# SiLU by one ScalarE function in a routed expert block, and its table of tiles built in three pieces

**Trace summary.** The page is one execution under the profiler, slowest core; times in us unless marked ns, Lnnn a source line. Parts: engine busy times, 40 slices in busy tenths (PEclk is TensorE's granted clock), DMA queues, the critical chain, the costliest instruction groups (busy, mean ns, idle before and its releaser), DMA issues.

```text
span 491.8 us, 9852 instructions
## 1 busy us (share of the span) xinstructions
PE 446.8 (91%) x3161; PEld 315.6 (64%) x3161; DVE 389.9 (79%) x1139; ACT 267.1 (54%) x504; POOL 268.2 (55%) x361
## 2 busy tenths in 40 slices
PE   5599989898998999998879899999999999999950
PEld 4378767677776767676555667667666676666720
DVE  7488888999999889997867778787787777876661
ACT  2779787878888797656423333334333343333310
POOL 5665273678776858866454004454544545546353
PEclk9599999999999999999989999999999999999985
DMA  7059995313131311211014606556465564631294
GB/s 208 1 185 390 400 406 195 102 47 130 63 88 38 100 71 36 77 33 47 18 39 136 216 1 222 164 202 202 168 220 169 200 209 160 222 108 38 86 321 133
DMA packets 33379, 71.93 MB, mean 146 GB/s; under 512 B 5168, under 2 KB 16688, under 8 KB 33328
## 3 DMA queue, kind: packets, MB, share of 16 engines
q1 hardware_dynamic: 27744, 60.69, 35.7%
q0 software_dynamic: 4864, 10.27, 6.3%
q10 hardware_dynamic: 720, 0.34, 0.4%
HBM read 38.16 MB, written 33.11 MB: 145 GB/s over the span
## 4 chain that ended last, share of the span: by engine, by line
PE 51%; DVE 17%; issue 16%; POOL 10%; ACT 3%; DMA 1%; POOLq 0%; ACTq 0%; DVEq 0%
PE bank L1384 15%; PE bank L1399 9%; POOL yscr L636 8%; PE bank L1265 7%; PE bank L1289 4%; DVE mx L940 3%; PE bank L1276 3%; PE bank L1202 2%; PE bank L1267 2%; PE bank L1360 2%; PE bank L1412 1%; POOL x L643 1%; DVE prob L944 1%; PE bank L1221 1%; PE bank L1321 1%
## 5 line engine op out<-in xcount | busy, mean ns | idle before, releaser
L636 POOL DMA_INDIRECT yscr<-yrow,goes x88 | 84.2, 957 | 113.1 <-DVE yrow L1128 93.0
L1384 PE MATMUL bank<-jhi,wbuf 128*128 128x512 f32 (+1 forms) x264 | 106.1, 442 | 1.4 <-DVE hg L1115 1.4
L1109 DVE SCALAR_TENSOR_TENSOR tg<-tg,bank 128x512 f32<-128x512 f32 (+1 forms) x90 | 61.0, 678 | 45.2 <-ACT tg L797 45.2
L797 ACT ACTIVATE tg<-bank 128x512 f32<-128x512 f32 (+1 forms) x90 | 53.7, 596 | 49.6 <-PE bank L1384 43.8
L1265 PE MATMUL bank<-kquad,qexp 128*128 128x256 f32 x256 | 75.0, 389 | 0.7 <-DVE prob L944 0.7
L628 POOL DMA_INDIRECT xscr<-xrow,rows_to x64 | 63.4, 990 | 21.3 <-issue 15.3
L1115 DVE TENSOR_TENSOR hg<-tg,bank 128x512 f32<-128x512 f32 (+1 forms) x90 | 61.7, 686 | 3.1
L803 ACT COPY ysb<-bank 128x512 f32<-128x512 f32 x30 | 17.6, 586 | 81.9 <-PE bank L1399 81.9
L1399 PE MATMUL bank<-hg,wdbuf 128*128 128x512 f32 x132 | 60.3, 592 | 0.0
L1384 PEld LDWEIGHTS bank<-jhi,wbuf 128*128 128x128 f32 (+1 forms) x264 | 47.4, 180 | 17.4 <-issue 5.3
L1265 PEld LDWEIGHTS bank<-kquad,qexp 128*128 128x128 f32 x256 | 41.3, 195 | 24.7 <-issue 16.6
(11 more groups left out here) (198 smaller groups left out, 823.4 us busy)
## 6 DMA issues: line engine op xcount, KB each, us to landing
wbuf<-wscr SPq DMA_DIRECT2D x22, 704.0 KB, 4.1
xscr<-xrow SPq DMA_DIRECT2D x28, 548.0 KB, 7.9
xbuf<-xscr SPq DMA_DIRECT2D x22, 274.0 KB, 3.7
wscr<-wbuf SPq DMA_DIRECT2D x7, 704.0 KB, 4.0
wdbuf<-in_wd SPq DMA_DIRECT2D x22, 192.0 KB, 4.3
kquad<-yscr SPq DMA_DIRECT2D x16, 256.0 KB, 3.8
raw<-in_wraw SPq DMA_DIRECT2D x8, 352.0 KB, 6.6
xg<-in_x SPq DMA_DIRECT2D x8, 256.0 KB, 6.1
```

Of the source, the lines that this page charges most:

```text
L636: gp.indirect_dma_start(out=yscr, out_offset=bass.IndirectOffsetOnAxis(ap=goes[:, j, k:k + 1].bitcast(U32), axis=0), in_=yrow[:, j % NYR, ...
L797: act.activation(tg[0:w, n % 2], bank[n % 2][0:w, :], ACT.Tanh, scale=0.5).then_inc(t_ok, 1)
L1109: dve.scalar_tensor_tensor(ag[0:w, n % 2], tg[0:w, n % 2], 1.0, bank[n % 2][0:w, :], ALU.add, ALU.mult).then_inc(a_ok, 1)
L1384: last = pe.matmul(bank[bk_][0:w, :], wt[:, off + o:off + o + w], xx[:, i % NXS], start=k == 0, stop=k == 2)
```

**Timings so far.**

| | before |
|---|---|
| three timed runs | 495.26, 495.78, 495.79 us (median 495.78) |
| profiled execution, its own time | 493.53 us |
| profiled execution, span | 491.8 us |
| TensorE matmul busy | 446.8 us (91%) |
| VectorE busy | 389.9 us (79%) |
| ScalarE busy | 267.1 us (54%) |
| GpSimd busy | 268.2 us (55%) |
| mean granted TensorE clock | 0.967 |

**Computes.**

```python
def _expert(h, g, u, d):
    return einsum('...i,hi->...h', silu(h @ g.T) * (h @ u.T), d)   # hidden width 352

out = _expert(x, sg, su, sd)                       # shared
probs = softmax(x @ wr.T + rb)                     # 7 experts
scores, idx = top_k(probs, 2); scores = scores / scores.sum(-1)
for e in range(7):
    out = out + w[..., e:e+1] * _expert(x, rg[e], ru[e], rd[e])   # w: scores put at idx
x = x + tanh(g_ffn) * out                          # x here is layernormed before _expert
```

**Patch.** The activation becomes `Silu` where it was `Tanh` of half the gate; VectorE's product `(tanh + 1) * gate` goes, and the factor 0.5 leaves the gate scalar (`htg` is now a view of `tgate`). `places` of a group comes ahead of its `expert_weights`. The table of tiles becomes three functions, called at steps LAST + 1, LAST + 2 and LAST + 3, each ahead of a slot. TensorE's `counts` comes behind the slot of its step. The first tile's weights are fetched once the first ten of the table's eighteen steps are done.

```diff
-        TAB = 18
+        WTAB, TAB = 10, 18
...
             def load_weights(j):
-                if j >= NWB:
+                if j == 0:
+                    sp.wait_ge(tab_ok, WTAB)
+                elif j >= NWB:
                     sp.wait_ge(y_ps, NFRONT + j - NWB + 1)
...
+            load_weights(0)
             sp.wait_ge(tab_ok, TAB)
-            load_weights(0)
             sp.wait_ge(scattered, 16 * 2 * NT * NG)
...
-                act.activation(tg[0:w, n % 2], bank[n % 2][0:w, :], ACT.Tanh, scale=0.5).then_inc(t_ok, 1)
+                act.activation(tg[0:w, n % 2], bank[n % 2][0:w, :], ACT.Silu).then_inc(t_ok, 1)
...
-                dve.tensor_scalar(htg[:], tgate[:, 1:2], 0.5, None, ALU.mult).then_inc(tbo_ok, 1)
...
-            def table():
+            def table_of_experts():
...
+            def table_of_tiles():
...
+            def table_of_rows():
...
                 dve.wait_ge(t_ok, n + 1)
-                dve.scalar_tensor_tensor(ag[0:w, n % 2], tg[0:w, n % 2], 1.0, bank[n % 2][0:w, :],
-                                         ALU.add, ALU.mult).then_inc(a_ok, 1)
-                dve.wait_ge(a_ok, n + 1)
                 dve.wait_ge(u_ps, n + 1)
...
-                dve.tensor_tensor(hg[0:w, n % HS], ag[0:w, n % 2], bank[2 + n % 2][0:w, :],
+                dve.tensor_tensor(hg[0:w, n % HS], tg[0:w, n % 2], bank[2 + n % 2][0:w, :],
                                   ALU.mult).then_inc(h_ok, 1)
...
-            for t in range(FIRST, LAST + 2):
+            for t in range(FIRST, LAST + 4):
...
                 for g in router_at(t, PLACE_AT, LAST_PLACE_AT):
+                    places(g)
                     expert_weights(g)
-                    places(g)
-                    if g == NG - 1:
-                        table()
                 if t == SLOT_AT - 1:
                     job_lo(0)
+                if t == LAST + 1:
+                    table_of_experts()
+                if t == LAST + 2:
+                    table_of_tiles()
+                if t == LAST + 3:
+                    table_of_rows()
                 for k in slots_at(t - 1):
                     slot(k)
-            for k in range(LAST - SLOT_AT, 3 * NJOB + 3):
+            for k in range(LAST + 2 - SLOT_AT, 3 * NJOB + 3):
...
-                if t == LAST:
-                    counts()
                 if t == SLOT_AT - 1:
                     job_transposes(0)
                 for k in slots_at(t):
                     slot(k)
+                if t == LAST:
+                    counts()
```

More of the change, by code:

```diff
@@ L129, in gated_block @@
         tgate = sb("tgate", [P, 2])
-        htg = sb("htg", [P, 1])
+        htg = tgate[:, 1:2]
         wr_sb = sb("wr_sb", [P, 8])
@@ L227, in gated_block @@
         tg = sb("tg", [P, 2, T])
-        ag = tg
         hg = sb("hg", [P, HS, T])
@@ L343, in gated_block @@
         t_ok = sem("t_ok")
-        a_ok = sem("a_ok")
         h_ok = sem("h_ok")
@@ L1019, in expert_weights @@
                 dve.wait_ge(w_ok, 6 * g + 3)
-                dve.scalar_tensor_tensor(xrow[:, g, :, WCOL:WCOL + E], lpick[:, :, 0:E], htg[:, 0:1],
+                dve.scalar_tensor_tensor(xrow[:, g, :, WCOL:WCOL + E], lpick[:, :, 0:E], htg,
                                          lrec[:].unsqueeze(2).broadcast_to([P, NT, E]),
@@ L1119, in finish @@
                 dve.wait_ge(yT_ps, i + 1)
-                dve.scalar_tensor_tensor(fin[:, g], bank[6][:].rearrange("p (m d) -> p m d", m=NT), htg[:, 0:1],
+                dve.scalar_tensor_tensor(fin[:, g], bank[6][:].rearrange("p (m d) -> p m d", m=NT), htg,
                                          x2[:, g], ALU.mult, ALU.add).then_inc(fin_ok, 1)
```

**Outcome.** Faster: a run takes 1.2% less time than it did.

| | before | after |
|---|---|---|
| timed runs beside each other, median of four | 495.52 us | 489.57 us (487.14 to 489.96) |
| ratio, 95% interval | | 0.9877 (0.9854 to 0.9900) |
| the same on a second occasion, median | 496.57 us | 488.56 us (488.26 to 489.10) |
| ratio, 95% interval | | 0.9849 (0.9825 to 0.9873) |
| profiled execution, its own time | 493.53 us | 489.96 us |

The change made the kernel faster by 5.95 us the first time and by 8.01 us the second. The two profiled executions lie only 3.6 us apart, as the one before ran 2.0 us under the median of 495.52 and the one after 0.4 us above that of 489.57; so the traces are compared here by stages and not by their ends. Slots are counted from 0.

The account below looks back on a forecast made before the run. TensorE was taken to bound most of the expert stage, with time to be had at 235 to 262 us. 1.4 + 2.9 + 1.6 + 0.85 - 1.2 + 0.7, about 6.2 us, gave 489.6 us, range 486.8 to 493.2.

Parts of the forecast that it names:

- what lies beside a full TensorE: Expert stage, 300 to 340 us: VectorE's product, 678 ns per chunk, runs beside the matmuls, so removing it there buys nothing.
- the first two waits for hidden products: Where the chunks begin, TensorE waits 1.30 and 0.85 us for `hg`; one 678 ns step less saves about 1.4 us.
- the wait for the last group's places: TensorE's wait of 2.92 us in the counting matmul, between 235 and 262 us, should go.
- the lower clock behind it: After the 2.92 us wait the clock is granted at 0.85 on average, slowing matmuls by some 1.6 us; should go.
- the third wait for hidden products: TensorE's third wait for `hg`, 0.85 us, behind the whole table of tiles, should go.
- the counting matmul stands behind its slot and the places ahead of the weights: Putting `counts` behind a slot and `places` ahead of the weights should remove the 2.92 and the 1.6 us.
- three added loads of ScalarE's function table: Near 231 and 250 us, Silu probably adds three 1283 ns loads; with the table's pieces, 1.2 us of new waits.
- The rival outcome of 499 us: Three loads, 3.85 us, land whole in the chain to the last group's scatter: about 499 us; slower given 0.10.
- the wait of 1.45 us ahead of the first tile: Wait for the first tile stays; its rows, landing at an estimated 271 us, just allow an advance of 6 us.
- the last results go out 0.7 us sooner: At the kernel's end `yrow` comes 0.7 us sooner.

**Why the forecast of the sum held and its division did not.**

The forecast was 489.6 us, added up from waits that should go; the kernel took 489.57 us. The stretch is the time from TensorE's first gate matmul of the first slot (a slot works one chunk of hidden units; they are counted from 0) to that of the first tile of gathered rows. It took 49.12 us before and 43.62 after.

The main cause: in some 25 us around the end of the attention stage (237 to 261 us in the trace before), while the last groups are routed and the table of tiles is made, TensorE waits 5.92 us for VectorE, and the change takes 0.68 us from VectorE's list in each chunk there. With Silu alone the kernel took 491.59 us against 495.74 (stretch 2.83 us shorter). With the moves alone (the counting matmul behind its slot, each group's places ahead of its expert weights, the table in three pieces, the first tile's weights fetched earlier) it took 494.05 against 495.74 (stretch 1.61 us shorter). With both it took 489.57 against 495.52 (stretch 5.50 us shorter). So 1.06 us of the stretch come only with the two together. The times alone do not show that: 4.15 and 1.69 us add up to 5.84, beside 5.95 and 8.01 measured for both. Of the 61 us of product that went, what lies beside a full TensorE (40.00 of 40.00 us from 300 to 340 us, before and after) bought nothing, as forecast.

The points of the stretch, in us from the first slot's first gate matmul to the first gate matmul of each:

```text
                          before   moves alone   Silu alone   both   both, counting matmul put back
slot 4                     10.92      10.86         9.46       9.45      9.46
slot 7                     23.55      21.48        21.35      19.33     20.21
slot 8                     30.22      25.59        27.50      23.44     23.87
slot 9                     32.13      29.23        29.32      26.17     26.01
slot 10                    33.99      32.36        31.15      28.47     27.98
first tile                 49.12      47.51        46.29      43.62     43.14
```

- Forecast: the first two waits for hidden products shorten by 1.4 us. Right. The gain at slot 4 is 1.47 us, and it is Silu's, as the moves alone give 0.06 there. The two waits shortened by 1.75 us, and a new one of 0.39 us for ScalarE stands beside them.
- Forecast: the wait for the last group's places, 2.92 us, goes, and with it the lower clock behind it, 1.6 us, and the third wait for hidden products, 0.85 us. Right in size: the gain is 2.75 us between slots 4 and 7, and 2.56 us between slots 7 and 8.
- Forecast: these go because the counting matmul stands behind its slot and the places ahead of the weights. As a division of the gain this step failed. The moves do take that wait and the lower clock away, and alone they are 4.63 us ahead at slot 8; but at the first tile 1.6 us of that is left, since VectorE, busy 14.19 of 15 us, hands the delay on as waits for the hidden products of 0.94, 1.59 and 1.03 us. Reordering a full list moved the wait here; the shorter chunk makes room for it. And of the two moves in the order of work only one pays: with the counting matmul put back ahead of its slot the stretch is 0.48 us shorter than in the changed kernel, as the table starts sooner; with the places put back behind the weights as well it is 2.5 us longer than that, of which 1.5 is the clock.
- Forecast: three added loads of ScalarE's function table, with the table of tiles in pieces, cost 1.2 us. The size is right, 1.28 us lost again between slot 8 and the first tile, but the loads have no part in it. With Tanh in Silu's place, so without the three loads, the stretch is 43.64 us against 43.62. One load ran while ScalarE waited for its input, and behind the other two the Silu was done before VectorE came to its chunk: at 234.79 us for a product that started at 235.10, and at 252.03 for one that started at 253.87. The rival outcome of 499 us, which needed the loads in the chain, was far off.
- The table's pieces: with Silu and the old order, the table in one piece costs a wait of 1.93 us for the hidden products; in three pieces, with the counting matmul and the places in the old order, there is none.
- Forecast: the wait of 1.45 us ahead of the first tile stays. Right, and it is 1.45 us in all eight profiles, also with Silu alone, where the fetch of its weights still waits for the whole table. In the trace after, TensorE transposes the tile's rows at 273.53 us without waiting for them, and most of the 1.45 us is what ScalarE (0.58) and VectorE (0.69) then need to split them.
- Forecast: the last results go out 0.7 us sooner. Wrong. The last indirect stores did start 0.6 us earlier against TensorE's last transposes, but from TensorE's last transposes to the end of the last addition it is 10.21 us before and 11.17 and 10.33 us in two profiles after. There VectorE waits for the rows that are read back from memory, 1.99 us for the last of them before, 1.72 and 2.23 in the two profiles after.

So the stretch was forecast at 5.55 us and measured at 5.50, of a gain in time of 5.95 the first time and 8.01 the second. No cause was found for what lies outside of the stretch. The part ahead of it took 230.06 to 232.14 us in the eight profiles, and the part behind it 211.60 to 213.64 us, without order by kernel; differences of up to 2 us there are not the change's as far as the traces show. The agreement of the total, 489.6 and 489.57 us, is therefore partly luck, as 0.7 us in the sum did not come, 0.45 us came from elsewhere, and the kernel before took 0.26 us less beside the changed one than the 495.78 us that the forecast started from.

One share of Silu's part is not certain either. Behind a wait of 2.21 us the clock stayed up in the profile of Silu alone, and behind 2.20 us it fell in the one with the counting matmul and the places put back. So 1.5 to 1.6 us of the stretch hang on which of the two an execution gets. In the profiles of the changed kernel, where TensorE has no wait over 0.7 us there but the 1.45 us ahead of the first tile, the clock stayed up both times.

**What to carry to other kernels.**

Look for the stretch where the engine that is off the critical path on average is full, and price a removed instruction there: VectorE was busy 55 us less here, and the 5.5 us that counted stood in some 25 us of the trace. Moving work within a full in-order list handed the wait to the next consumer here, so a move and a cut have to be tried alone and together. For a load of ScalarE's function table, look at when the consumer of the activation behind it comes: here none came before the Silu was done, and three loads of 1283 ns cost the stretch nothing.

**What the runs showed of the hardware.**

- In the trace after, the load of ScalarE's function table for Exp ended 0.5 us before Exp started, and so ahead of the wait for Exp's input: 248.09 to 249.37 us, Exp at 249.89. The Trainium skill, "ScalarE: Activation LUTs", section "What ACT_TABLE_LOAD costs", gives 1283 ns for the load, which this trace has to the nanosecond, and 1380 ns of draining beside it, about 2.66 us for a switch. Here the next activation starts 1.30 us after the start of the load (250.13 to 251.43), so that no drain is seen, and the measured 1.30 us decides.
- TensorE's clock did not follow from the length of one wait alone. Behind waits of 2.92 us (the kernel before) and 2.20 us (counting matmul and places put back) its 128x512 matmuls went from 0.40 to 0.63 us, at a granted clock of 0.53 from 254.4 to 258.0 us and of 0.50 from 253.5 to 256.0 us, so at the lower level of 1.2 GHz. Behind a wait of 2.21 us (Silu alone) they stayed at 0.40, at a granted clock of 1.00. In the attention stage a wait of 1.58 us for the same operation stands in the profiles before and after alike, and the granted clock from 60 to 80 us was 1.00 before and 0.91 after (0.50 from 68 to 70 us). Before, then after:

```profile
65.62 0.33 PE L1249 MATMUL bank<-ident,seld 128*128 128x128 f32 x1 [1.58 <-POOL seld L597]
60.00:80.00 20.00, 18.42 (x189) 13.91 (x188) 17.55 (x59) 16.90 (x35) 11.82 (x20) 1.00 0.99 384
...
65.75 0.33 PE L1255 MATMUL bank<-ident,seld 128*128 128x128 f32 x1 [1.58 <-POOL seld L597]
60.00:80.00 20.00, 18.42 (x182) 14.24 (x181) 15.35 (x56) 16.13 (x33) 11.44 (x18) 0.91 0.98 385
```
